# One chunk of 64 tokens a slab in place of two of 32, with the thin products beside the low-rank value product

## The chip, the cores and the metric

One core of a Trainium2 chip runs the whole kernel. TensorE multiplies matrices, VectorE and ScalarE work elementwise and empty PSUM (the memory TensorE writes to, eight banks), GpSimd works elementwise and issues indirect DMAs, SyncE issues the other DMAs. The metric is the time of one execution on the device in microseconds (us); the kernel before takes 496.62 us (median of three runs, 496.48 to 498.25).

## The reference, cut to what matters

A one-layer language model tower on 4 x 512 tokens with 256 channels: token embedding, an RWKV-7 style mixer with 4 heads of 64 channels, and a mixture of 8 experts of which each token takes the best one.

```
h = table[tokens] + bias
x = layernorm(h); xx = previous token's x - x             # six mixes x + xx * x_r, x_w, ...
r, k, v = xr @ Wr, xk @ Wk, xv @ Wv
w = decays from tanh(xw @ w1) @ w2;  a = sigmoid(a0 + xa @ a1 @ a2);  g = sigmoid(xg @ g1) @ g2
v = v + (v - v) * sigmoid(v0 + xv @ v1 @ v2)
kk = normalised(k * k_k);  k = k * (1 + (a - 1) * k_a)
for each token:  S = S * w + (S @ -kk) (kk * a)^T + v k^T;   y = S @ r      # per head, 64 x 64
y = groupnorm(y) * ln_w + ln_b + (r * k * r_k).sum() * v
h = h + (y * g) @ Wo
n = layernorm(h);  e = argmax(n @ w_red @ wg^T)
h = h + score * (gelu(n @ W1[e] + b1[e]) @ W2[e] + b2[e])
```

## The kernel before, in words

Everything is float32. The 2048 tokens are worked in 8 slabs of 256 columns. A slab holds 64 tokens of each of the 4 batches, as two chunks (`CH = 2`) of `L = 32` tokens; the 128 partitions hold the four batches, a quarter of 32 rows each. The recurrence over tokens is done by chunks: within a chunk all token pairs are products of keys, queries and decays under a triangular mask, and only the state goes from chunk to chunk.

The steps of a slab have names, and each engine goes through the same list of names in program order: `turns()` reads `ORDER` (step and the number of slabs it runs ahead) for turns -3 to 6, and then `LAST`, which writes out the end of slab 7, the routing (`G.` for the first 6 slabs, `H.` for the rest), fill-in matmuls (`U.n`, the identity times itself, `UNITS`) and the 23 sorted expert tiles (`T.`). Waits between engines are semaphores. So the list is the order of every queue; an instruction waits for its semaphores, and all behind it on its engine wait with it.

The steps that the change touches:
- `P.k`, `P.r` (`headed`, L959), `P.v`, `O.out` (`by_token`, L966): projections of 256 columns. `P.norm` (L1062), `P.wup`, `P.g` (L971), `P.lg` (L1047), `P.lwa`, `P.vga`: norms and the low-rank products.
- `P.lv` (L1011, L1012): the low-rank value product (32 columns of the array) and beside it, at column 64, 8 columns of expert logits of the embedding. `R.e` (L1019) turns these 8 columns back to tokens. `P.rt` (L1067): the sums r * k * r_k per head, 2 columns a product. `Z.l` (L1027): the logits of the mixer's output, 8 columns a product; VectorE then takes the best expert.
- `P.cum` (L1056, L1057): running sums of the log decays over the two chunks; ScalarE turns them into decays (`P.decay`); VectorE multiplies them in (`P.ar`, `P.kP`, `P.bP`).
- `P.M` (L1087): masks of keys against queries, 64 products of tile 64x32, which VectorE masks and copies out in `P.masks` (L665 to L672), together with the start of the inverse.
- `Q.X0`, `Q.T0` to `Q.X3`, `Q.T3` (L1097 to L1147): the inverse of a unit triangular 32x32 matrix per batch, head and chunk, by doubling: 32 products of 32x32 each, and between them an operation of VectorE (mask) or two (add, transpose).
- For each of the two chunks `Q.W` (L1155 to L1173, L1228 to L1247: products with the values and the state), `Q.A` (L1180, L1189: solve), `Q.S` (L1196 to L1220, L1269 to L1294: new state and outputs). ScalarE copies between W and A and between A and S (L492 to L501), VectorE adds to the state (L709, L712).
- `O.sq`, `O.red`, `O.yn`, `O.zT`, `O.out`, `O.add`: norm of the outputs, gate, output projection, residual.

After slab 6 SyncE stores the rows and scalars (`keep`) and loads an expert's first weights per sorted tile (`load_w`); GpSimd fetches the rows of a tile (L378) and scatters its result (L370). All second weights `W2` are loaded near the start (L265, eight DMAs). One expert tile is `T.x` (L1365, transposes), `T.h` (L1378, 8 products of 128 columns), `T.o` (L1391, 4 products of 256 columns). Each float32 product is recorded as two matmuls in the trace, a transpose as one.

## Time and profile before

| | |
|---|---|
| median of 3 runs | 496.62 us (496.48 to 498.25) |
| the profiled execution (its span) | 497.2 us |
| TensorE busy, matmuls | 443.8 us (89%), 10801 records |
| VectorE busy | 306.6 us (62%) |
| ScalarE busy | 202.4 us (41%) |
| GpSimd busy | 167.8 us (34%) |
| mean granted clock of TensorE | 0.93 of full speed |
| first matmul / first inverse round of slab 0 / of slab 7 | 17.1 / 56.4 / 343.9 us |
| first matmul of an expert tile / end of the last | 387.3 / 487.7 us |

How to read it: the timeline lists instructions by start time, merged when alike; a busy time of a pipelined matmul contains its latency, so the time of a group of matmuls is read from its start to the start of the next group. The granted clock is 1.00 for 2.4 GHz and 0.50 for 1.2 GHz. Idle time of an engine that is not the bound costs nothing.

### The profile page before, as it was taken

What the parts mean: (1) busy time and instruction counts of PE and PEld (TensorE: products, weight loads), DVE (VectorE), ACT (ScalarE), POOL (GpSimd) and SP (SyncE); (2) the same over time, 40 slices, a digit from 0 to 9 for tenths busy, and PEclk for the clock granted to TensorE, in tenths of its full rate; (3) what the DMA queues carried; (4) which work ended last, traced back from release to release, by engine and by line L of the source; (5) the groups of instructions that cost most, each with busy time, mean ns of one, the idle gap of its engine ahead of it and who ended that gap; (6) DMA issues with size and microseconds to landing.
All of it is one profiled execution on the core that took longest, in us unless ns stands there. A gap on an engine that the chain in (4) does not pass through costs nothing.

```text
span 497.2 us, 23727 instructions
## 1 busy us (share of the span) xinstructions
PE 443.8 (89%) x10801; PEld 361.0 (73%) x10801; DVE 306.6 (62%) x775; ACT 202.4 (41%) x420; POOL 167.8 (34%) x153
## 2 busy tenths in 40 slices
PE   0568999999999999999999999899878899999991
PEld 0446778787778768776876787788657788999981
DVE  2647778495588379369747945855573673545441
ACT  1275664672374375256338415612101631222220
POOL 4744433153150423215133401521202207554321
PEclk9996999997997999699799979969998999999997
DMA  8860000000000000000000000000052329666410
GB/s 269 326 234 2 3 5 4 4 5 3 26 5 3 25 5 4 3 26 4 3 25 5 5 24 5 4 4 25 5 148 92 86 60 316 223 203 197 134 44 21
DMA packets 14015, 32.13 MB, mean 65 GB/s; under 512 B 4121, under 2 KB 7068, under 8 KB 13788
## 3 DMA queue, kind: packets, MB, share of 16 engines
q1 hardware_dynamic: 10908, 22.44, 13.7%
q0 software_dynamic: 3008, 8.19, 5.1%
q8 instruction: 85, 1.39, 1.1%
q14 instruction: 14, 0.11, 0.1%
HBM read 25.47 MB, written 5.15 MB: 62 GB/s over the span
## 4 chain that ended last, share of the span: by engine, by line
PE 64%; issue 12%; DVE 9%; POOL 8%; ACT 4%; DMA 2%; DVEq 0%; POOLq 0%; ACTq 0%
PE ps L959 8%; PE ps L966 6%; POOL out L370 4%; PE ps L1087 3%; POOL arena L378 3%; PE ps L971 3%; PE ps L978 2%; PE ps L1228 2%; PE ps L1311 2%; PE ps L1062 1%; PE ps L1039 1%; DVE arena L592 1%; PE ps L1155 1%; PE ps L1027 1%; PE ps L1067 1%
## 5 line engine op out<-in xcount | busy, mean ns | idle before, releaser
L592 DVE SCALAR_TENSOR_TENSOR arena<-arena 128x256 f32<-128x256 f32 x96 | 48.4, 553 | 5.2 <-PE ps L1012 4.2
L1391 PE MATMUL ps<-arena 128*128 x184 | 44.0, 381 | 2.5 <-ACT arena L549 0.9
L1378 PE MATMUL ps<-arena 128*128 128x128 f32 x368 | 45.6, 277 | 0.5 <-issue 0.5
L1378 PEld LDWEIGHTS ps<-arena 128*128 128x128 f32 x368 | 43.1, 192 | 3.9 <-issue 3.7
L959 PE MATMUL ps<-arena 128*128 128x256 f32 x128 | 44.0, 505 | 0.8 <-DVE arena L592 0.8
L549 ACT ACTIVATE arena<-arena 128x512 f32<-128x512 f32 x23 | 14.5, 631 | 65.8 <-DVE arena L906 65.8
L370 POOL DMA_INDIRECT out<-arena x23 | 22.6, 981 | 49.2 <-DVE arena L918 48.6
L1391 PEld LDWEIGHTS ps<-arena 128*128 128x128 f32 x184 | 33.1, 190 | 7.2 <-issue 3.5
L378 POOL DMA_INDIRECT arena<-kept,arena x23 | 22.8, 993 | 44.8 <-DVE arena L849 30.8
L959 PEld LDWEIGHTS ps<-arena 128*128 128x128 f32 x128 | 31.4, 257 | 8.0 <-issue 1.7
L966 PE MATMUL ps<-arena 128*128 128x256 f32 x128 | 33.1, 403 | 0.0
L321 POOL TENSOR_TENSOR arena<-arena 128x512 f32<-128x512 f32 x8 | 8.4, 1044 | 64.8 <-ACT arena L435 64.8
L342 POOL TENSOR_TENSOR arena<-arena 128x512 f32<-128x512 f32 x8 | 10.2, 1271 | 57.6 <-ACT arena L464 57.6
L395 ACT ACT_TABLE_LOAD x22 | 28.2, 1283 | 1.0 <-PEq L1461 0.8
L914 DVE TENSOR_TENSOR arena<-ps,arena 128x256 f32<-128x256 f32 x23 | 9.8, 425 | 28.5 <-PE ps L1391 26.6
L966 PEld LDWEIGHTS ps<-arena 128*128 128x128 f32 x128 | 24.1, 198 | 4.3 <-issue 0.7
L733 DVE TENSOR_TENSOR arena<-ps,arena 128x512 f32<-128x512 f32 x8 | 5.5, 690 | 34.2 <-PE ps L966 34.2
L906 DVE TENSOR_TENSOR arena<-ps,arena 128x512 f32<-128x512 f32 x23 | 15.9, 691 | 13.7 <-PE ps L1378 13.7
L989 PE MATMUL ps<-arena 128*128 128x128 f32 x32 | 5.7, 304 | 20.1 <-ACT arena L412 17.1
L318 POOL TENSOR_TENSOR arena<-arena 128x512 f32<-128x512 f32 x8 | 8.7, 1092 | 40.3 <-DVE arena L603 40.2
L422 ACT COPY arena<-ps 128x512 f32<-128x512 f32 x8 | 4.7, 586 | 38.8 <-PE ps L959 38.8
L989 PEld LDWEIGHTS ps<-arena 128*128 128x128 f32 x32 | 3.7, 151 | 22.8 <-issue 22.8
(312 smaller groups left out, 1106.1 us busy)
## 6 DMA issues: line engine op xcount, KB each, us to landing
arena<-W SPq DMA_DIRECT2D x23, 514.0 KB, 4.7
arena<-W SPq DMA_DIRECT2D x8, 512.0 KB, 8.7
kept<-arena SPq DMA_DIRECT2D x8, 256.0 KB, 3.2
arena<-W SPq DMA_DIRECT2D x4, 256.0 KB, 4.9
arena<-b SPq DMA_DIRECT2D x1, 1024.0 KB, 15.5
arena<-consts SPq DMA_DIRECT2D x1, 820.0 KB, 5.4
arena<-kept,arena POOLq DMA_INDIRECT x23, 4.6
out<-arena POOLq DMA_INDIRECT x23, 2.5
```

The source lines that it names most:

```text
L370: pool.indirect_dma_start(out=out[:, :], out_offset=bass.IndirectOffsetOnAxis(ap=(rows_u if i < FIRST else out_u)[:, i:i + 1], axis=0), in ...
L378: pool.indirect_dma_start(out=x_s[q % XB], out_offset=None, in_=kept[0:1 + 128 * (T1 if q < FIRST else TILES), :], in_offset=bass.Indirect ...
L395: A.preload_act_table_set(name)
L549: A.activation(hT[i % 2], h_pre[i % 2], ACT.Gelu).then_inc(s["act_ok"], 1)
L592: last = V.scalar_tensor_tensor(out=mix[j % 3][:, p, :], in0=xx[:, p].rearrange("p b t -> p (b t)"), scalar=mixed_by[MIXES[j]][:, p:p + 1] ...
L906: V.tensor_tensor(h_pre[b], ps[:, 2 + b, :].rearrange("p (m t) -> p m t", m=HC), W1_s[i % WB][:, 2 * HID:2 * HID + HC].unsqueeze(2).broadc ...
L959: last = mul(pair(ps[:, bank, :], h2), w[:, kt, h2 * 128:(h2 + 1) * 128], src[:, kt, :], start=kt == 0, stop=kt == 1)
L966: last = mul(ps[:, bank, c * C:(c + 1) * C], src[:, kt, c * 128:(c + 1) * 128], w[:, kt, :], start=kt == 0, stop=kt == 1)
L971: last = mul(ps[:, bank, c * C:(c + 1) * C], src[0:rows, c * 128:(c + 1) * 128], w[0:rows, :], start=True, stop=True)
L1087: last = mul(ps[quarter(b), bank, u * 2 * L:(u + 1) * 2 * L], chunk(src, h // 2, c)[half(hp), quarter(b)], ar[par][half(hp), h // 2, c, b, ...
L1378: last = mul(ps[:, 2 + b, m * 128:(m + 1) * 128], W1_s[i % WB][:, p * HID + m * 128:p * HID + (m + 1) * 128], x_sT[b][:, p, :], start=p == ...
L1391: last = mul(ps[:, 1, b * C:(b + 1) * C], hT[b][:, m, :], W2_sb[:, bass.ds(e * (HC * C) + m * C, C)], start=m == 0, stop=m == HC - 1)
```

## The change

A slab becomes one chunk of 64 tokens for each batch. Batch b = 2c + e has its 64 tokens on partition half e and its channels in column block c; tokens, masks and constants are laid out for that. The mask products `P.M` become `P.Mb` and `P.Mk`, 16 products of tile 64x64 with 128 columns each, one after the other through the same two PSUM banks, so that `P.Mk` waits until VectorE has copied `P.Mb` out (`P.nb`; `P.mk` copies the other). The triangular matrices are 64x64: four doubling rounds work on their two 32x32 diagonal blocks as before (`P.t0` folds the two column halves together), and a fifth round, `Q.X4` and `Q.T4`, 16 products each, gives the block beside them; GpSimd (`Q.T3`) and VectorE (`Q.T4`) put the 64x64 matrix together. There is one `Q.W`, `Q.A`, `Q.S` a slab, in tiles of 64x64, and one state addition.

`P.lv` now has four products in four column groups of 32: the low-rank value product, the logits of the mixer's output of an earlier slab, the logits of the embedding, and the sums r * k * r_k; `R.e` transposes all 128 rows at once and VectorE takes each part. `P.rt` alone stays for slab 7, `Z.l` for slabs 5 to 7. `P.cum` needs no product across chunks. `UNITS` is empty and no `U.n` stands in `LAST`. Five of the eight `W2` blocks are loaded at the start (`HELD`), three after the last slab's masks, since they lie where the mixer's buffers were. ScalarE's table is asked for at every step that needs one. All steps stand in a new order.

The rows below are those of the programs in order of issue: line, operation, tile, partitions by columns written, how often.

TensorE, before, from the sums of `P.rt` to `P.M` of the next slab (one chunk's A and S between, L978 are transposes of keys, L959 is `P.k`):

```order
L1067 MATMUL ps<-arena 128x2 x4
L1019 MATMUL ps<-arena 128x8 x2
L1180 MATMUL ps<-arena 32x64 x16
L1189 MATMUL ps<-arena 64x64 x8
L978 MATMUL ps<-arena 128x128 x4
L1196 MATMUL ps<-arena 64x64 x8
L1202 MATMUL ps<-arena 32x64 x8
L1209 MATMUL ps<-arena 64x64 x8
L1214 MATMUL ps<-arena 64x64 x8
L1220 MATMUL ps<-arena 32x64 x8
L959 MATMUL ps<-arena 128x256 x4
L1087 MATMUL ps<-arena 32x64 x64
```

TensorE, after, the same place (L1007 is `P.k`, L1072 `R.e`, L1225 T4, L1151 Mb and then Mk, L1259 and L1269 A, L1277 and L1283 S, L1026 transposes of keys):

```order
L1007 MATMUL ps<-arena 128x256 x4
L1072 MATMUL ps<-arena 128x128 x2
L1225 MATMUL ps<-arena 32x32 x16
L1151 MATMUL ps<-arena 64x128 x16
L1259 MATMUL ps<-arena 64x64 x16
L1269 MATMUL ps<-arena 64x64 x16
L1151 MATMUL ps<-arena 64x128 x16
L1277 MATMUL ps<-arena 64x64 x16
L1283 MATMUL ps<-arena 64x64 x16
L1026 MATMUL ps<-arena 128x128 x8
```

The sums and the 8-row transposes are gone from this place, A and S of the only chunk stand around Mk, and both transposes to tokens follow S.

VectorE, before, from the masks to the mask of X0 (L712, L715 the state; L592 a mix; L675 X0):

```order
L665 TENSOR_TENSOR arena<-ps,arena 128x512
L667 TENSOR_TENSOR arena<-arena 128x256
L668 TENSOR_TENSOR arena<-ps,arena 128x512
L670 TENSOR_TENSOR arena<-arena 128x256
L672 STREAM_TRANSPOSE arena<-arena 128x256
L712 TENSOR_TENSOR arena<-ps,arena 128x2x2x128
L715 TENSOR_TENSOR arena<-arena 128x512
L592 SCALAR_TENSOR_TENSOR arena<-arena 128x256 x2
L675 TENSOR_TENSOR arena<-ps,arena 128x256
```

VectorE, after (L690 the mask of Mb, L706 that of Mk, L751 and L754 the state, L757 the norm's sums, L710 X0):

```order
L690 TENSOR_TENSOR arena<-ps,arena 128x1024
L696 TENSOR_TENSOR arena<-arena 128x512
L698 TENSOR_TENSOR arena<-arena 128x256
L700 TENSOR_TENSOR arena<-arena 128x256
L702 STREAM_TRANSPOSE arena<-arena 128x256
L706 TENSOR_TENSOR arena<-ps,arena 128x1024
L751 TENSOR_TENSOR arena<-ps,arena 128x2x2x128
L754 TENSOR_TENSOR arena<-arena 128x512
L635 SCALAR_TENSOR_TENSOR arena<-arena 128x2
L636 SCALAR_TENSOR_TENSOR arena<-arena 128x2
L757 TENSOR_REDUCE arena<-arena 128x8
L710 TENSOR_TENSOR arena<-ps,arena 128x256
```

The masks are twice as wide and one step longer, and the norm's sums now stand ahead of X0's mask.

The end, before (TensorE, from the first list of expert rows L1342 to the counts of the second list, L1336 and L1337; L1275 and L1294 outputs of slab 7, L1357 rows of a tile, L1391 T.o, L1365 T.x, L1378 T.h):

```order
L1342 MATMUL ps<-arena 128x128 x12
L1275 MATMUL ps<-arena 32x64 x8
L1294 MATMUL ps<-arena 32x64 x8
L1357 MATMUL ps<-arena 128x5
...
L1391 MATMUL ps<-arena 128x256
L1378 MATMUL ps<-arena 128x128 x8
L1365 MATMUL ps<-arena 128x128 x2
L1336 MATMUL ps<-arena 128x32
L1337 MATMUL ps<-arena 128x32
```

The counts stood behind the second T.h. The end, after (behind S of slab 7, L1283; L1014 O.out, L1332 the first list, L1347 its rows, L1292 and L1081 transposes and logits, L1355 T.x, L1326 and L1327 the counts, L1368 T.h):

```order
L1283 MATMUL ps<-arena 64x64 x16
L1014 MATMUL ps<-arena 128x256 x4
L1332 MATMUL ps<-arena 128x128 x12
L1347 MATMUL ps<-arena 128x5
L1292 MATMUL ps<-arena 128x128 x4
L1081 MATMUL ps<-arena 128x8 x4
L1014 MATMUL ps<-arena 128x256 x4
L1355 MATMUL ps<-arena 128x128 x2
L1326 MATMUL ps<-arena 128x32
L1327 MATMUL ps<-arena 128x32
L1368 MATMUL ps<-arena 128x128 x8
```

The counts moved ahead of the first T.h; no fill-in matmul stands between these rows, and slab 7 is finished ahead of the first expert matmul.

The diff, cut to its core:

```
+HELD = 5
...
-ORDER = """Q.X0:0 F.xn:2 P.norm:1 O.red:-1 Q.T0:0 E.norm:2 P.v:1 Q.X1:0 P.lv:1 Q.T1:0 P.lwa:1 F.xT:2 E.turn:2 O.yn:-1 N.st:-2
...
+ORDER = """O.zT:-1 F.xT:2 E.turn:2 Q.X2:0 F.xx:2 P.vga:1 E.out:1 Q.T2:0 P.wup:1 Q.W:0 P.key:1 Q.X3:0 F.stats:3 P.cum:1 Q.T3:0 P.decay:1 P.bP:1
...
-UNITS = [(4, 0), (4, 0), (3, 0), (3, 0), (2, 0), (2, 0), (3, 0), (2, 0), (9, 6), (2, 6), (5, 6), (5, 6), (5, 6)]
...
+LAST = """P.rt:7 Q.X2:7 Z.l:5 Z.c:5 Q.T2:7 P.q:7 G.dif:0 G.exp:0 G.cnt:0 Q.X3:7 O.zT:6 G.rank:0 Q.T3:7 G.score:0 Z.l:6 Q.X4:7 G.own:0
...
+UNITS = []
...
+        shared = at[0] + HELD * HC * C
+        W2_sb = carve(E * HC * C)
+        ffn_only = at[0]
+        at[0] = shared
...
-            for e in range(E):
+            for e in range(HELD):
...
-            sp.wait_ge(s["u_ok"], 4 * (SLABS - 1) + 1)
+            sp.wait_ge(s["qg_ok"], SLABS)
+            sp.wait_ge(s["mk_ok"], SLABS)
+            sp.wait_ge(s["u_ok"], 5 * (SLABS - 1) + 1)
+            for e in range(HELD, E):
+                sp.dma_start(W2_sb[:, e * HC * C:(e + 1) * HC * C], W2[e]).then_inc(s["w2_in"], 16)
...
+                elif step == "Q.T3":
+                    pool.wait_ge(s["t_ok"], 5 * i + 4)
+                    after(pool, "sa_ps", i)
+                    P.tensor_tensor(t_f.rearrange("p u (k t) -> p u k t", k=2), t_m.unsqueeze(2).broadcast_to([128, UN, 2, L]),
+                                    cst["own_half"].unsqueeze(1).unsqueeze(3).broadcast_to([128, UN, 2, L]), ALU.mult).then_inc(s["t_ok"], 1)
...
+                elif step == "P.nb":
+                    dve.wait_ge(s["m_ps"], 2 * i + 1)
+                    after(dve, "y_ps", i - 1)
+                    V.tensor_tensor(n_b[par], ps[:, 2:4, :].rearrange("p k (u x) -> p (k u) x", x=2 * SL),
+                                    cst["within"].unsqueeze(1).broadcast_to([128, UN, 2 * SL]), ALU.mult).then_inc(s["nb_ok"], 1)
...
+                    V.tensor_tensor(t_w, n_b[par][:, :, 0:SL], cst["pairs"].unsqueeze(1).broadcast_to([128, UN, SL]), ALU.mult).then_inc(s["t0_ok"], 1)
+                    dve.wait_ge(s["t0_ok"], 3 * i + 1)
+                    V.tensor_tensor(t_m, t_w[:, :, 0:L], t_w[:, :, L:SL], ALU.add).then_inc(s["t0_ok"], 1)
+                    dve.wait_ge(s["t0_ok"], 3 * i + 2)
+                    V.tensor_tensor(t_m, t_m, cst["eye"].unsqueeze(1).broadcast_to([128, UN, L]), ALU.add).then_inc(s["t0_ok"], 1)
...
+                elif step == "Q.T4":
+                    dve.wait_ge(s["t_ps"], 5 * i + 5)
+                    dve.wait_ge(s["t_ok"], 5 * i + 5)
+                    V.scalar_tensor_tensor(out=t_f[:, :, L:SL], in0=ps[:, 6, 0:UN * L].rearrange("p (u t) -> p u t", u=UN), scalar=cst["own_half"][:, 0:1],
+                                           in1=t_f[:, :, L:SL], op0=ALU.mult, op1=ALU.add).then_inc(s["tf_ok"], 1)
...
+                    if i >= 1:
+                        after(dve, "rtv_ok", i - 1)
+                        V.tensor_copy(rt.rearrange("p (c h) -> p c h", c=CH), turned[:, :, 96:96 + H]).then_inc(s["rt_ok"], 1)
+                    if i >= 3:
+                        earlier = slice((i - 3) * CH, (i - 2) * CH)
+                        dve.wait_ge(s["el_kept"], i - 2)
+                        V.tensor_tensor(logits[:, earlier, :], turned[:, :, 32:32 + E], emb_lg[:, earlier, :], ALU.add).then_inc(s["logits_ok"], 1)
...
                 elif step == "P.lv":
-                    pe.wait_ge(s["fold_ok"], 2)
+                    pe.wait_ge(s["fold_ok"], 2 if i == 0 else 3)
+                    after(pe, "zT_ok", i - 2)
+                    after(pe, "rk_ok", i)
+                    after(pe, "g_ok", i)
                     for kt in range(2):
                         mul(ps[0:32, 0, 0:NT], v1_sb[:, kt, :], mix[2][:, kt, :], start=kt == 0, stop=kt == 1)
-                        last = mul(ps[64:64 + E, 0, 0:NT], wl[:, kt, :], xT[:, kt, 1:CH + 1, :].rearrange("p c t -> p (c t)"), start=kt == 0, stop=kt == 1)
+                        mul(ps[32:64, 0, 0:NT], wol[:, kt, :], zT[:, kt, :], start=kt == 0, stop=kt == 1)
+                        mul(ps[64:96, 0, 0:NT], wl[:, kt, :], xT[:, kt, :], start=kt == 0, stop=kt == 1)
+                        last = mul(ps[96:128, 0, 0:NT], r_k_of[:, kt, :], pair(rk, kt), start=kt == 0, stop=kt == 1)
                     last.then_inc(s["lv_ps"], 1)
...
-                        last = nc.tensor.transpose(ps[:, 0, c * E:(c + 1) * E], el_T[64:64 + E, c * 128:(c + 1) * 128], ident[64:64 + E, 64:64 + E])
+                        last = nc.tensor.transpose(ps[:, 0, c * 128:(c + 1) * 128], thin[:, c * 128:(c + 1) * 128], ident)
...
-                        mul(pair(ps[:, 2, :], h2), sig_w[:, 0, h2 * 128:(h2 + 1) * 128], cst["tri"], start=True, stop=False)
-                        last = mul(pair(ps[:, 2, :], h2)[:, 128:256], sig_w[:, 1, h2 * 128:(h2 + 1) * 128], cst["tri"][:, 0:128], start=False, stop=True)
+                        for c in range(CH):
+                            last = mul(chunk(ps[:, 2, :], h2, c), sig_w[:, c, h2 * 128:(h2 + 1) * 128], cst["tri"], start=True, stop=True)
...
+                elif step in ("P.Mb", "P.Mk"):
+                    keys = step == "P.Mk"
+                    src = kP if keys else bP
+                    if keys:
+                        pe.wait_ge(s["kP_ok"], n)
...
+                    for turn in range(2):
+                        if turn:
+                            pe.wait_ge(s["m_half"], 2 * i + 1 + keys)
+                        for h2 in range(2):
+                            for e in range(2):
+                                for c in range(CH):
+                                    hp, b = (c + turn) % 2, 2 * c + e
+                                    h = 2 * h2 + hp
+                                    last = mul(ps[half(e), 2 + c, h * 2 * SL:(h + 1) * 2 * SL], pair(src, h2)[half(hp), b * SL:(b + 1) * SL],
+                                               ar[par][half(hp), h2, b, :], start=True, stop=True)
+                        if not turn:
+                            last.then_inc(s["m_half"], 1)
...
+                elif step == "Q.X4":
+                    pe.wait_ge(s["u_ok"], 5 * i + 5)
+                    for u in range(UN):
+                        for e in range(2):
+                            last = mul(ps[quarter(2 * e + 1), 6, u * L:(u + 1) * L], n_b[par][quarter(2 * e), u, L:SL], u_m[quarter(2 * e), u, :], start=True, stop=True)
+                    last.then_inc(s["x_ps"], 1)
+                elif step == "Q.T4":
+                    pe.wait_ge(s["x_ok"], 5 * i + 5)
+                    for u in range(UN):
+                        for e in range(2):
+                            q = quarter(2 * e + 1)
+                            last = mul(ps[quarter(2 * e), 6, u * L:(u + 1) * L], y_t[q, u, :], t_m[q, u, :], start=True, stop=True)
...
+                    for part, bank in ((0, 4), (1, 5)):
+                        for c in range(CH):
+                            for h in range(H):
+                                for e in range(2):
+                                    last = mul(ps[half(e), bank, c * C + h * HS:c * C + (h + 1) * HS], m_k[half(e), c * H + h, part * SL:(part + 1) * SL],
+                                               vc[par][half(e), c, half(h)], start=c == 0 and h == 0, stop=False)
+                        last.then_inc(s["w_half"], 1)
+                    after(pe, "s_ok", i)
+                    for across, part in ((1, 0), (1, 1), (0, 0), (0, 1)):
+                        pe.wait_ge(s["w_half"], 4 * i + 1 + part + 2 * (1 - across))
+                        for c in range(CH):
+                            for h2 in range(2):
+                                for e in range(2):
+                                    hp, b = (e + across) % 2, 2 * c + e
+                                    h = 2 * h2 + hp
+                                    last = mul(ps[half(e), 4 + part, c * C + h * HS:c * C + (h + 1) * HS], ar[par][half(hp), h2, b, part * SL:(part + 1) * SL],
+                                               state[half(hp), b, h2, :], start=False, stop=part == 0)
+                        if across:
+                            last.then_inc(s["w_half"], 1)
+                        elif part == 0:
+                            last.then_inc(s["w_ps"], 1)
...
+                            for e in range(2):
+                                last = mul(ps[half(e), 4, c * C + h * HS:c * C + (h + 1) * HS], t_f[half(e), c * H + h, :], w_s[half(e), c, half(h)], start=True, stop=True)
```

## Rows read from the trace of the kernel before

**Rows 1.** Windows: length, busy PE, PEld, DVE, ACT, POOL, clock, DMA, GB/s; by stretch.

```profile
56.40:92.80 36.40, 35.50 (x1245) 27.49 (x1244) 26.19 (x55) 20.01 (x40) 12.13 (x10) 1.00 0.02 5
...
343.90:387.30 43.40, 35.03 (x1109) 30.69 (x1097) 25.02 (x94) 6.83 (x20) 7.15 (x7) 0.96 0.26 79
387.30:487.70 100.40, 96.09 (x649) 86.17 (x649) 53.56 (x146) 27.70 (x53) 39.81 (x41) 1.00 0.48 153
...
92.80:133.90 41.10, 40.86 (x1269) 32.01 (x1269) 27.56 (x66) 20.99 (x43) 13.11 (x11) 0.92 0.04 11
...
sum 211.20, PE 206.64 PEld 161.86 DVE 143.29 ACT 106.78 POOL 64.79; mean PE 41.33 PEld 32.37 DVE 28.66 ACT 21.36 POOL 12.96
```

**Rows 2.** Windows around the first fall of the clock, in slab 1.

```profile
108.30:115.40 7.10, 6.86 (x223) 6.22 (x222) 6.93 (x24) 3.65 (x8) 1.04 (x1) 0.98 0.02 6
115.40:122.00 6.60, 6.60 (x100) 4.84 (x98) 3.68 (x9) 0.71 (x2) 2.44 (x3) 0.50 0.00 0
```

**Rows 3.** Timeline of TensorE, W of one chunk: start, us, line, tile, shape, records.

```profile
69.19 1.11 PE L1155 MATMUL ps<-arena 32*32 32x64 f32 x64
70.23 0.43 PE L1159 MATMUL ps<-arena 64*32 64x64 f32 x16
...
71.33 0.92 PE L1047 MATMUL ps<-arena 128*128 128x256 f32 x3
```

**Rows 4.** Timeline of TensorE, from P.rt to the masks of the next slab.

```profile
75.74 1.05 PE L1067 MATMUL ps<-arena 128*128 128x2 f32 x8
76.72 0.28 PE L1019 MATMUL ps<-arena 8*128 8x8 f32 x2
76.94 0.66 PE L1180 MATMUL ps<-arena 32*32 32x64 f32 x32
...
77.91 0.66 PE L978 MATMUL ps<-arena 128*128 128x128 f32 x4
...
80.23 2.00 PE L959 MATMUL ps<-arena 128*128 128x256 f32 x8
82.16 1.89 PE L1087 MATMUL ps<-arena 64*32 64x64 f32 x128
83.98 0.26 PE L1228 MATMUL ps<-arena 32*32 32x64 f32 x4
```

**Rows 5.** Timeline of TensorE, one round of the inverse.

```profile
56.43 0.75 PE L1097 MATMUL ps<-arena 32*32 32x32 f32 x64
57.12 1.12 PE L1062 MATMUL ps<-arena 128*128 128x512 f32 x2
```

**Rows 6.** Timeline of TensorE, running sums and logits.

```profile
108.94 0.70 PE L1056 MATMUL ps<-arena 128*128 128x256 f32 x2
...
110.36 0.96 PE L1027 MATMUL ps<-arena 128*128 128x8 f32 x8
```

**Rows 7.** Groups of VectorE by line and shape, slabs 2 to 5: busy, mean ns, idle.

```profile
L712 DVE TENSOR_TENSOR arena<-ps,arena 128x512 f32<-128x512 f32 x4 | 2.8, 694 | 11.7 <-PE ps L1288 11.7
...
L665 DVE TENSOR_TENSOR arena<-ps,arena 128x512 f32<-128x512 f32 x4 | 2.7, 682 | 0.0
...
L681 DVE STREAM_TRANSPOSE arena<-arena 128x256 f32<-128x256 f32 x4 | 1.8, 448 | 0.1
```

**Rows 8.** Groups of ScalarE by line, slabs 2 to 5: its table loads.

```profile
L395 ACT ACT_TABLE_LOAD x8 | 10.3, 1283 | 0.1
```

**Rows 9.** Timeline of TensorE, the end of the last slab and the lists.

```profile
352.56 1.11 PE L1125 MATMUL ps<-arena 32*32 32x32 f32 x64
...
387.27 2.03 PE L1378 MATMUL ps<-arena 128*128 128x128 f32 x16
...
408.36 0.37 PE L1357 MATMUL ps<-arena 128*128 128x18 f32 x2
```

**Rows 10.** Window, a stretch of expert tiles.

```profile
445.00:465.00 20.00, 20.00 (x140) 18.23 (x139) 9.99 (x21) 4.45 (x10) 10.97 (x11) 1.00 0.68 206
```

**Rows 11.** The page's DMA issues: size, us to landing.

```profile
arena<-W SPq DMA_DIRECT2D x8, 512.0 KB, 8.7
```

547 lines of the change are left out of this document (226 added, 321 removed).

## The prediction, before any run of the changed kernel

> **What bounds the kernel now.** I read the busy times by stretch first. From the first round of the matrix inverse of slab 0 (56.4 us) to that of slab 7 (343.9 us) TensorE has nearly no gap: 35.50 of 36.40 us in slab 0, and over the five regular slabs 206.64 of 211.2 us, so 41.33 us of work in a period of 42.24 us; VectorE is busy for 28.66 us of it, ScalarE for 21.36, GpSimd for 12.96 [rows 1]. The main loop is bound by TensorE, so TensorE's instructions are what the sum counts. Two stretches differ: from 343.9 to 387.3 us (the last slab and the first routing) TensorE waits for chains, and from 387.3 to 487.7 us it works through 23 sorted expert tiles [rows 1].
>
> Next the granted clock by stretch. In slab 1 it is 0.92 on the mean [rows 1]: it was still 0.98 from 108.3 to 115.4 us and 0.50, the lower of the two levels, from 115.4 to 122.0 us [rows 2]. Slabs 1 to 6 have one such fall each, all at that place of the program; the first stands here. So a period holds about 0.08 x 42.24 = 3.4 us that only the lower clock costs, and the work at the full clock is 41.33 - 3.4 = 37.9 us.
>
> The clock fell while TensorE was busy for 6.86 of 7.10 us [rows 2], so no idle gap led to it; what stood there were thin products (8 and 2 columns) and tiles of 32 rows. The Trainium skill (TensorE: Matmul & The Clock Gate, "Why this matters for your kernels") puts a drop of the clock down to stretches without matmuls. By that rule the loop before would have kept its full clock, which the row denies; for the loop after it gives the full clock and the same sum as below, while the row leaves room for a rival.
>
> Then the timeline of TensorE, start to start, gives the price of each group of one shape.
>
> **TensorE, part by part, per slab at the full clock.** Each matmul is two records.
> - W (products with values and state). One chunk takes 70.23 - 69.19 = 1.04 us and then 71.33 - 70.23 = 1.10 us [rows 3], two chunks 4.28 us. The mask products, 128 records of 64 columns over four tiles at once, take 1.82 us from 82.16 us to the next group (their row says 1.89) [rows 4]: 14.2 ns each, 57 ns within one tile. After, W is 128 records of 64 columns in tiles of 64x64, of which two have work at a time: 128 x 57 / 2 = 3.65 us. Bounds: 1.8 (four at once) and 7.3 us (one at a time); I take the middle, since the rows show distinct tiles running together. -0.6 us.
> - A and S (solve, new state, outputs). 80.23 - 76.94 = 3.29 us a chunk, less about 0.6 for the transposes between (0.66 by their row), which stay [rows 4]: 2.70, two chunks 5.4 us. After: 64 records on two tiles (1.82 us) and 64 on four (0.91 us), 2.7 us; bounds 1.8 and 5.5. -2.7 us.
> - Mask products. 1.82 us before; after, 64 records of twice the columns over four tiles, again 1.82 us, but each half of Mb and Mk now waits for its own first half to drain, about 0.25 us twice. +0.5 us; bounds 0 and +2.3 (two tiles at once).
> - Inverse. X and T keep their shapes: 57.12 - 56.43 = 0.69 us for 64 records [rows 5], of which 64 x 28.5 / 4 = 0.46 us streams and 0.23 us is the changeover of shape. The new X4 and T4 have 32 records on two tiles each, 0.69 us each. +1.4 us; bounds +0.7 and +2.2.
> - Thin products. The sums for r_k (76.72 - 75.74 = 0.98 us) [rows 4] and the logits (0.96 us) [rows 6] leave the loop from slab 1 and up to slab 4; they stand in the column groups beside the low-rank value product. That product keeps its time if four column groups run together, as the mask products' four do; +0.9 us if only two did. The turn back becomes two 128-wide transposes, +0.1. In all -1.8 us.
> - The running sum of decays takes 110.36 - 108.94 = 1.42 us [rows 6] for 768 columns, and has 512 after: -0.4 us.
> - Neighbours of one shape now stand together (both transposes to tokens; g and r; O.out and lg; k and R.e): four changeovers of 0.23 us, -0.9 us.
> Sum: -0.6 - 2.7 + 0.5 + 1.4 - 1.8 - 0.4 - 0.9 = -4.5 us, so 33.4 us of work.
>
> **VectorE and ScalarE.** The two masks are 128x1024 each where one of 128x512 took 682 ns [rows 7]; I take 1.2 us each (between 0.68 and 1.36), +1.1 us. Folding the two column halves adds a 256-wide add and widens the pairs product, +0.7. The fifth round adds a transpose (448 ns [rows 7]) and an add like it, +0.9. One of two state additions (694 ns [rows 7]) goes, -0.7; the copies after R.e add 0.2. VectorE: 28.66 + 2.2 = 30.9 us. It has cover in the period, but not everywhere: from Mb on it does the first mask, four small steps, the second mask and the state addition in that order, 1.2 + 0.69 + 3 x 0.45 + 1.2 + 0.69 = 5.1 us (the three steps of 256 columns like the transpose), while TensorE has A, Mk, S and the transposes, about 4.4 us. Mk waits for the first mask (its banks), A for the last part of the inverse, and X0 for the state addition (its bank); queued behind X0 is all of TensorE. I count 0.6 + 0.2 + 0.7 = 1.5 us of waits a slab; bounds 0 and 5.1. The period is then 33.4 + 1.6 = 35.0 us.
>
> ScalarE loads its tables four times a slab where it did twice, 1283 ns each [rows 8]: 21.36 + 2.6 = 24 of 35 us. The load ahead of the decays lies after the copy of W's result, under X3 and the running sum; without that cover it costs 1.3 us a slab. GpSimd's one more product a slab (T3) is hidden: 12.96 + 1.1 of 35 us, and T4 comes about 5 us later.
>
> **The sum, in the profile's own time.**
> - To X0 of slab 0: 56.4 us before. r_k's sums (0.98 us), g (about 1 us, half of r) and r (1.93 us, like k from 80.23 to 82.16 us [rows 4]) no longer stand ahead, the wait of Mk and the table loads come in with about 2 us: 54.5.
> - Slab 0: 36.4 [rows 1], without the logits' gain 33.
> - Five regular periods: 5 x 35.0 = 175, before 211.2.
> - Slab 6 up to X0 of slab 7: 343.9 - (92.8 + 211.2) = 39.9 before [rows 1]; after, k and the input transposes have no later slab to serve: 31.5.
> - X0 to X2 of slab 7: 352.56 - 343.9 = 8.7 [rows 1, 9]; the fill-in matmuls between go: 7.
> - X2 to the first expert matmul: 387.27 - 352.56 = 34.7 [rows 9]. One chunk's W, A, S leaves the chain; a fifth round and a W of 3.65 us come in; VectorE's routing steps stay. Without fill-ins TensorE has gaps, and I give 3 us to the lower clock: 38; bounds 28 and 44.
> - Expert tiles: 100.4 us [rows 1]. One tile is 26 records, and 140 records take 20 us [rows 10], so 23 tiles need about 85; some 15 are lost, most of it since the second list of rows is ready only at 408.36 us [rows 9], 21 us after the first expert matmul. In the new order its counts stand ahead of the first tile, and its rows behind the second: 92; bounds 88 and 100. Three of the eight experts' second weights are loaded behind the last masks instead of at the start; 512 KB landed 8.7 us after their issue [rows 11], so three take at most 26 us, under the 38 us above, and would add up to that without this cover.
> - After the last matmul: 497.2 - 487.7 = 9.5, as before.
> 54.5 + 33 + 175 + 31.5 + 7 + 38 + 92 + 9.5 = 440.5 us. The profiled execution, 497.2 us, stands 0.6 us above the median of the runs, so I predict **440 us**.
>
> **Rivals.**
> - The clock still falls once a slab. For it: rounds X and T remain on a quarter of the array, X4 and T4 use less, and waits come in. Against it: slab 0 has clock 1.00 [rows 1] with the same small tiles but without the logits; the thin products are what leaves, and W, A, S and the masks use half the array or all of it. Price 3.4 us in six slabs: 461 us.
> - VectorE becomes the bound: the 5.1 us chain and its queue in order are late more often. For it: 30.9 of 35 us is 88%, and a wait at the head of its queue holds up all behind it. Against it: the fill between X and T still covers most rounds. With a period of 38 us, 7 x 3 = 21 us more: 461 us. The Trainium skill says the same (TensorEngine Tiling, "PSUM Bottleneck"): tiling speeds the products up, emptying PSUM not, and that may be the next bound. Here the rows keep VectorE under TensorE by 2.5 us of work.
> - Slower: the 64x64 tiles do not run together. Then W costs 3.65 us more, A and S 2.7, the masks 1.8, X4 and T4 0.9: 9.1 us a slab, 64 us in seven, 504 us. It decides from 8.4 us a slab on. Against it: four tiles of 64x32 take 14.2 ns a record.
>
> **How the numbers follow.** Forecast 0.62 (its own range 427 to 453, from +-1.5 us a period and +-8 at the end), lower clock 0.20, VectorE 0.12, tiles one at a time 0.04, something between that comes out even 0.02. About 0.5% is what a measurement of this kernel can tell from no change. Faster 0.94, within it 0.02, slower 0.04. The range 425 to 468 takes in the first three cases with some room and leaves out the fourth.
>
> **What would show it.** Right: X0 of slab 0 to X0 of slab 7 in about 240 us; clock 1.00 in the middle of the loop; W near 3.65 us; waits of 1 to 2 us a slab at Mk, A and X0, all released by VectorE; the second list within 10 us of the first expert matmul. Wrong: W above 5 us (tiles), a fall of the clock in each slab, VectorE over 90% busy in the loop with TensorE waiting in most rounds, or more than 44 us between X2 and the first expert matmul.

## The result, and the profile after

The changed kernel takes 449.59 us (median of four runs, 447.96 to 451.45) against 496.55 us before: a ratio of 0.906, 95% interval 0.902 to 0.911. The forecast was 440 us, in a range of 425 to 468. The profiled execution has a span of 446.4 us and took 448.2, so 1.8 us lie around the span.

First the windows by stage, as in [rows 1] (length, busy PE, PEld, DVE, ACT, POOL, clock, DMA, GB/s): slab 0, the five regular slabs in one row, slab 6, the last slab to X2, from there to the first expert matmul, and the expert tiles.

```profile
53.20:87.44 34.24, 31.52 (x989) 25.44 (x989) 28.30 (x55) 22.32 (x40) 13.05 (x10) 1.00 0.02 4
87.44:263.47 176.03, 168.87 (x5001) 137.60 (x5002) 160.68 (x333) 116.57 (x219) 72.04 (x59) 1.00 0.04 11
263.47:297.42 33.95, 31.94 (x988) 25.69 (x989) 27.77 (x57) 19.71 (x35) 13.42 (x11) 1.00 0.04 12
297.42:305.13 7.71, 6.16 (x268) 5.33 (x268) 6.22 (x19) 1.10 (x3) 4.62 (x4) 0.83 0.02 4
305.13:340.05 34.92, 29.12 (x597) 26.60 (x597) 24.19 (x111) 5.87 (x17) 9.22 (x9) 0.74 0.47 148
340.05:436.99 96.94, 91.36 (x606) 83.22 (x606) 49.96 (x127) 23.22 (x47) 39.31 (x40) 0.98 0.50 156
```

The regular period is 176.03 / 5 = 35.2 us where [rows 1] had 42.2, and its clock is 1.00 where slab 1 had 0.92. Of the 7.0 us, 4.1 are less work at the full clock (33.8 us for 37.9) and 3.4 the price of the lower clock that is gone; 0.5 us more waiting goes against them (1.4 us for 0.9). TensorE is busy for 33.8 us of the period and VectorE for 32.1: by busy time the kernel has moved from one full engine to two that are nearly full. Put beside the terms of the forecast:

| stretch | forecast | measured |
|---|---|---|
| to X0 of slab 0 | 54.5 | 53.2 |
| slab 0 | 33 | 34.2 |
| five periods | 175 | 176.0 |
| slab 6 | 31.5 | 34.0 |
| X0 to X2 of slab 7 | 7 | 7.7 |
| X2 to the first expert matmul | 38 | 34.9 |
| expert tiles | 92 | 96.9 |
| behind the last matmul | 9.5 | 9.4 |
| sum | 440.5 | 446.4 |

Of slab 1, the timeline of TensorE (start, us, line, shape, records; the tile is rows*columns of the array). The low-rank value product in four column groups comes first, then W, and then Mb, A, Mk and S up to the transposes to tokens.

```profile
95.07 0.38 PE L1062 MATMUL ps<-arena 128*32 128x256 f32 x1
95.08 0.40 PE L1063 MATMUL ps<-arena 128*32 128x256 f32 x1
95.08 0.40 PE L1064 MATMUL ps<-arena 128*32 128x256 f32 x1
95.09 0.40 PE L1065 MATMUL ps<-arena 128*32 128x256 f32 x1
...
96.07 0.75 PE L1184 MATMUL ps<-arena 32*32 32x32 f32 x64
...
102.94 1.91 PE L1236 MATMUL ps<-arena 64*64 64x64 f32 x58
...
106.47 0.75 PE L1205 MATMUL ps<-arena 32*32 32x32 f32 x64
...
115.97 1.42 PE L1151 MATMUL ps<-arena 64*64 64x128 f32 x32
117.22 1.03 PE L1259 MATMUL ps<-arena 64*64 64x64 f32 x29
...
118.83 1.42 PE L1151 MATMUL ps<-arena 64*64 64x128 f32 x32
120.06 0.65 PE L1277 MATMUL ps<-arena 64*64 64x64 f32 x32
120.54 1.11 PE L1283 MATMUL ps<-arena 64*64 64x64 f32 x32
121.58 1.09 PE L1026 MATMUL ps<-arena 128*128 128x128 f32 x8
```

The four products of a group start within 0.02 us of each other in these rows (0.04 in the later groups), and all four together take 96.07 - 95.07 = 1.00 us. In the kernel before, the value product with one thin product beside it took 62.56 - 61.57 = 0.99 us, so the two that were added cost nothing:

```profile
61.57 0.40 PE L1011 MATMUL ps<-arena 128*32 128x256 f32 x1
...
62.56 0.75 PE L1118 MATMUL ps<-arena 32*32 32x32 f32 x64
```

W takes 106.47 - 102.94 = 3.53 us for 128 records, 27.6 ns each, half of the 57 ns of one tile: two tiles have work at a time. A with the values' share of the state takes 1.61 us and S 1.52 us, Mb 1.25 and Mk 1.23 us; before, A and S took 5.4 us for two chunks, counted as twice the first, and the masks 1.82 us [rows 4].

Where TensorE waits in the five regular slabs (line, releaser: us in total, times, longest):

```profile
PE ps L1163 <- DVE arena L751: 3.8, 6, 1.0
PE ps L1212 <- DVE arena L737: 2.0, 4, 0.6
```

L1163 is X0, which waits for the state addition L751; the first of its six waits ends at 87.44 us, just ahead of the five slabs. L1212 is T3, which waits for the mask of X3's result, L737. Two more gaps, 0.6 us at T3 and 0.5 us at L1019 in slab 1, end with nothing that the profile shows. What VectorE does ahead of those two, and GpSimd at the same time:

```profile
103.47 1.56 DVE L658 TENSOR_TENSOR arena<-arena 128x512 f32<-128x512 f32 x1
104.96 1.75 DVE L660 TENSOR_TENSOR arena<-arena 128x512 f32<-128x512 f32 x1
106.63 0.68 DVE L662 SCALAR_TENSOR_TENSOR arena<-arena 128x512 f32<-128x512 f32 x1
...
121.14 1.19 DVE L706 TENSOR_TENSOR arena<-ps,arena 128x1024 f32<-128x1024 f32 x1
122.25 0.67 DVE L751 TENSOR_TENSOR arena<-ps,arena 128x512 f32<-128x512 f32 x1
```

```profile
103.22 1.27 POOL L331 TENSOR_TENSOR arena<-arena 128x512 f32<-128x512 f32 x1 [4.35 <-ACT arena L470]
104.57 1.60 POOL L333 TENSOR_TENSOR arena<-arena 128x512 f32<-128x512 f32 x1
```

Two things stand here that the experiments take apart: the state addition is queued behind the 1.19 us mask of Mk, and the two products of the key take 1.56 and 1.75 us while GpSimd is at work, the next operation, of the same size, 0.68 us after it.

### The profile page after: what moved, and what is told of

It is laid out like the page before. It is cut to its first block, busy times and chain, and to the rows that moved or that the text cites. A ratio compares the mean times of both kernels' runs of the same rounds, so it can differ in the third digit from the quotient of the medians.

```text
span 446.4 us, 19573 instructions
## 1 busy us (share of the span) xinstructions
PE 387.6 (87%) x8623; PEld 324.7 (73%) x8623; DVE 331.3 (74%) x786; ACT 213.6 (48%) x409; POOL 180.1 (40%) x161
## 4 chain that ended last, share of the span: by engine, by line
PE 37%; DVE 25%; issue 16%; POOL 9%; ACT 7%; DMA 3%; POOLq 0%; DVEq 0%; ACTq 0%
PE ps L1007 6%; PE ps L1014 5%; POOL out L381 4%; POOL arena L389 4%; DVE arena L613 3%; PE ps L1019 2%; DVE arena L690 2%; DVE arena L696 2%; DVE arena L706 2%; PE ps L1117 2%; PE ps L1236 2%; DVE arena L658 1%; PE ps L1163 1%; PE ps L1177 1%; PE ps L1170 1%
## 5 line engine op out<-in xcount | busy, mean ns | idle before, releaser
L613 DVE SCALAR_TENSOR_TENSOR arena<-arena 128x256 f32<-128x256 f32 x96 | 54.1, 611 | 2.2 <-PE ps L1065 1.9
L1368 PE MATMUL ps<-arena 128*128 128x128 f32 x368 | 46.4, 282 | 2.2 <-ACT arena L561 2.2
L1368 PEld LDWEIGHTS ps<-arena 128*128 128x128 f32 x368 | 45.0, 198 | 2.7 <-issue 2.3
L1381 PEld LDWEIGHTS ps<-arena 128*128 128x128 f32 x184 | 33.2, 190 | 8.3 <-issue 4.8
L1007 PE MATMUL ps<-arena 128*128 128x256 f32 x128 | 35.8, 429 | 2.4 <-DVE arena L613 2.4
L1007 PEld LDWEIGHTS ps<-arena 128*128 128x128 f32 x128 | 26.8, 215 | 6.9 <-issue 2.5
L1014 PE MATMUL ps<-arena 128*128 128x256 f32 x128 | 31.3, 385 | 0.6 <-DVE arena L803 0.4
L336 POOL TENSOR_TENSOR arena<-arena 128x512 f32<-128x512 f32 x8 | 8.7, 1092 | 56.1 <-ACT arena L482 56.1
L1014 PEld LDWEIGHTS ps<-arena 128*128 128x128 f32 x128 | 23.6, 190 | 7.5 <-issue 4.7
L955 DVE TENSOR_TENSOR arena<-ps,arena 128x512 f32<-128x512 f32 x23 | 15.9, 691 | 16.0 <-PE ps L1368 16.0
L331 POOL TENSOR_TENSOR arena<-arena 128x512 f32<-128x512 f32 x8 | 13.2, 1653 | 35.7 <-ACT arena L470 35.7
L1151 PE MATMUL ps<-arena 64*64 64x128 f32 x512 | 21.4, 281 | 3.6 <-DVE arena L690 1.4
L1151 PEld LDWEIGHTS ps<-arena 64*64 64x64 f32 x512 | 13.9, 131 | 8.9 <-PE ps L1151 5.2
L312 POOL DMA_INDIRECT arena<-table,arena x16 | 15.8, 986 | 9.2 <-DMA arena<-tokens 4.6
L344 POOL TENSOR_TENSOR arena<-arena 128x512 f32<-128x512 f32 x8 | 8.4, 1044 | 27.3 <-DVE arena L793 26.6
```

Of the source, the lines that this page charges most:

```text
L312: pool.indirect_dma_start(out=res[:, t, :], out_offset=None, in_=table[:, :], in_offset=bass.IndirectOffsetOnAxis(ap=ids[:, t:t + 1], axis ...
L613: last = V.scalar_tensor_tensor(out=mix[j % 3][:, p, :], in0=xx[:, p, :], scalar=mixed_by[MIXES[j]][:, p:p + 1], in1=xT[:, p, :], op0=ALU. ...
L955: V.tensor_tensor(h_pre[b], ps[:, 2 + b, :].rearrange("p (m t) -> p m t", m=HC), W1_s[i % WB][:, 2 * HID:2 * HID + HC].unsqueeze(2).broadc ...
L1007: last = mul(pair(ps[:, bank, :], h2), w[:, kt, h2 * 128:(h2 + 1) * 128], src[:, kt, :], start=kt == 0, stop=kt == 1)
L1014: last = mul(ps[:, bank, c * C:(c + 1) * C], src[:, kt, c * 128:(c + 1) * 128], w[:, kt, :], start=kt == 0, stop=kt == 1)
L1151: last = mul(ps[half(e), 2 + c, h * 2 * SL:(h + 1) * 2 * SL], pair(src, h2)[half(hp), b * SL:(b + 1) * SL], ar[par][half(hp), h2, b, :], s ...
```

## Experiments: what holds the clock

The forecast gave two reasons for a clock that stays up: the thin products leave the loop, and W, A, S and the masks use half the array or all of it. Five runs put them to the test.

**The thin products put back, in the changed kernel.**

```
-... Q.X4:0 P.k:2 R.e:1 Q.T4:0 N.st:-1 P.Mb:1 ...
+... Q.X4:0 D.l:0 P.k:2 R.e:1 Q.T4:0 D.r:1 N.st:-1 P.Mb:1 ...
```

D.l and D.r are the matmuls of the old logits and sums, into a bank that Mb overwrites.

> The changed kernel, with the thin products of the kernel before put back into the loop as extra work that nobody reads (8 records of 8 columns behind X4, 8 records of 2 columns behind T4, in slabs 1 to 6). Theory A (the thin products made the clock fall): the granted clock falls again once a slab, its mean goes from 1.00 to about 0.92, and the period from 35.2 to about 35.2 + 1.9 + 3.4 = 40.5 us; in all about 480 us. Theory B (the fall came from the tiles of 32 rows in W, A and S, which are gone): the clock stays 1.00, the period is 35.2 + 1.9 = 37.1 us, in all about 461 us.

463.5 us, and the clock is 1.00 in slabs 1 to 6; the five periods are 37.3 us on the mean. This is close to theory B's time, 461 us. At these places the thin products alone don't bring the fall back.

**Fewer thin products, in the kernel before.**

```
-for c in range(CH):
-    for h2 in range(2):
-        last = mul(ps[:, 1, ... 2 columns], chunk(rk, h2, c), r_k_of[:, 2 * h2:2 * h2 + 2], ...)
+last = mul(ps[:, 1, 0:UN], rk[:, 0:128], ident[:, 0:UN], start=True, stop=True)
```

(and the logits in the same way)

> The kernel before, with each group of four thin matmuls (logits, sums for r_k) replaced by a single one of as many columns, so that 4 of 16 records a slab are left; the sums and logits are then not the reference's. Theory A (thin products): the clock stays 1.00 in slabs 1 to 6, the period goes from 42.2 to 42.2 - 3.4 - 1.4 = 37.4 us, in all about 496.6 - 6 x 4.8 = 468 us. Theory B (tiles of 32 rows): the clock still falls once a slab, the period is about 40.8 us, in all about 488 us.

494.2 us; the kernel before beside it had 496.2 us in a spread of 485.6 to 507.4, so no gain can be told. Windows of its slabs 1 and 2, X0 to X0:

```profile
91.19:129.90 38.71, 37.00 (x1254) 28.67 (x1253) 27.53 (x66) 21.01 (x43) 13.12 (x11) 1.00 0.04 11
129.90:172.19 42.29, 39.94 (x1253) 30.75 (x1252) 29.02 (x71) 21.60 (x45) 13.12 (x11) 0.92 0.04 10
```

Slab 1 keeps its clock, and its period is 1.3 us above theory A's; slabs 2 to 5 fall as before (0.92 each), and slab 6 too (0.83). So the fall needs no more than a quarter of the thin products, and theory A as written falls. Whether they have a part in it isn't shown: one slab of one execution is little, as slab 1 also differs between executions of one program (below).

**Tiles of 32 rows put back, alone and with the thin products.**

```
+elif step == "D.s" and i >= 2:        # behind T4, ahead of Mb
+    for g in range(2):
+        for u in range(UN):
+            for b in range(B):
+                mul(ps[quarter(b), 2 + g, ...], n_b[1 - par][quarter(b), u, ...], vc[1 - par][quarter(b), ...], ...)
```

> The changed kernel with extra work that nobody reads: 128 records in tiles of 32x32 with 64 columns, as the kernel before had them in W, behind T4 in slabs 2 to 7. Theory B (tiles of 32 rows made the clock fall): the clock falls once a slab to a mean near 0.92, the period goes from 35.2 to about 35.2 + 1.8 + 3.4 = 40.4 us, in all about 449.6 + 6 x 5.2 = 481 us. Theory C (neither they nor the thin products alone do it; it takes the two together, or a wait with them): the clock stays 1.00, the period is 37.0 us, in all about 461 us.

> The changed kernel with both kinds of extra work, the thin products behind X4 and T4 and the 128 records of 32x32 tiles right after them. Theory B and C both expect the clock to fall here, to a mean near 0.92: period 35.2 + 1.9 + 1.8 + 3.4 = 42.3 us, in all about 492 us. Theory D (neither has to do with it): clock 1.00, period 38.9 us, in all about 472 us.

462.8 us and 475.5 us. The clock is 1.00 in slabs 0 to 6 of both; a window of the second, slab 3:

```profile
167.08:206.79 39.71, 38.37 (x1145) 31.65 (x1145) 31.99 (x72) 23.49 (x45) 14.65 (x12) 1.00 0.03 10
```

The small work adds about its own time and no more. B falls with the first run, and B and C fall with the second, where both had expected a fall: neither kind of small work, nor the two together at this place, lowers the clock of the changed kernel.

**A wide product between the small ones, in the kernel before.**

```
-Z.l:-1 Q.T3:0 P.rt:1 R.e:1 Q.A0:0 ...
+Z.l:-1 Q.T3:0 P.rt:1 R.e:1 D.w:1 Q.A0:0 ...
```

> The kernel before, with 8 records of 128 rows and 256 columns that nobody reads put between the thin products and the first A of each slab (about 1.0 us of work a slab in seven slabs), and nothing else changed. Theory E (it is the run of thin products and small tiles with no wide product between them that ends in the lower clock): the clock stays near 1.00, the period goes from 42.2 to 42.2 - 3.4 + 1.0 = 39.8 us, in all about 482 us, faster by extra work. Theory F (what stands next to what doesn't matter): the clock falls as before, the period is 43.2 us, in all about 503 us.

Windows of its slabs 2 and 3:

```profile
137.98:179.73 41.75, 41.61 (x1273) 32.34 (x1272) 28.39 (x71) 21.52 (x46) 13.13 (x11) 0.96 0.04 10
179.73:220.16 40.43, 39.84 (x1273) 31.35 (x1273) 28.38 (x71) 21.49 (x46) 13.11 (x11) 1.00 0.04 11
```

Three of the five regular slabs keep a clock of 1.00, two have 0.96 where every one had 0.92 or less. It is not one lucky execution: over whole executions the mean granted clock was 0.953 to 0.968 in all ten, and 0.919 to 0.954 in thirteen of the kernel before beside them. Nothing was taken away, so what stands between the small steps matters, which is theory E's side of the question. The gain is smaller than it said: the periods are 41.0 us on the mean (with 1.0 us of extra work in each), not 39.8, and the time, 496.6 us, is the same as the kernel before within its interval (ratio 1.003, 0.997 to 1.009), since slab 0, which had no fall to lose, and the stretch behind the loop took 2.8 and 2.7 us longer.

What follows: the clock did stay up, as forecast, and neither of the two reasons given for it is borne out. The changed kernel also has k, the output and the gate's product between its last rounds, and tiles of twice the rows in W, A and S. Nor is it out of danger: in the run with fill-ins below, which leaves slab 1 as it is, the clock fell there once:

```profile
87.19:124.72 37.53, 35.42 (x1001) 29.02 (x1001) 31.93 (x62) 23.46 (x44) 14.65 (x12) 0.95 0.03 11
```

Which of the differences carries how much was not separated and stays open. Each run has one profiled execution, so a fall that comes in some executions only could have been missed in the runs that put small work back.

## Experiments: what sets the period now

**The state addition ahead of the mask of Mk.**

```
-... P.Mk:1 P.t0:1 P.mk:1 Q.S:0
+... P.Mk:1 P.t0:1 Q.S:0 P.mk:1
```

> The changed kernel, with VectorE's addition of the state ahead of the mask of Mk in its queue (two neighbouring steps of the order changed over). Theory A (X0 waits 0.4 to 1.0 us a slab only because the state addition stands behind that 1.2 us mask): X0's wait goes, the period falls by about 0.7 us, in all 5 us less than the changed kernel (about 444.5 us). Theory B (VectorE is the bound of this half of the slab, so the mask's time is only moved to the next wait): T0 or r waits instead, the period stays 35.2 us, the time about 449.5 us.

445.7 us (442.2 to 446.2), 3.9 us less than the changed kernel (448.0 to 451.5). X0 no longer waits; the wait at T3 stays (1.6 us in four slabs). Slab 4 of it:

```profile
192.56:226.94 34.38, 33.61 (x1002) 27.44 (x1001) 32.56 (x72) 23.26 (x45) 14.93 (x12) 1.00 0.04 11
```

Slabs 3 to 5 have 34.4 us each, 0.8 us less in the first two of them and 0.5 in the last; slabs 1 and 2 have 35.9 and 35.3 and gained nothing. Theory A, in three slabs of five; outside the five, slabs 0 and 6 gained 1.0 and 1.3 us.

**Half of ScalarE's table loads.**

```
-... P.decay:1 P.bP:1 O.out:-1 P.ar:1 P.lg:1 P.kP:1 ...
+... Q.W:0 P.lg:1 P.key:1 ... P.decay:1 P.bP:1 O.out:-1 P.ar:1 P.kP:1 ...
```

> The changed kernel, with the gate's first product (and ScalarE's sigmoid on it) ahead of the decays, so that ScalarE loads its tables twice a slab and not four times. Theory A (the loads are hidden, as the prediction counted them): ScalarE's busy time falls by 2 x 1.28 = 2.6 us a slab, the period stays within 0.3 us of 35.2, the time within 2 us of 449.6. Theory B (a load stands in the chain from the running sum over the decays to Mb): the period falls by about 1.3 us, in all about 9 us less, 440 us.

```profile
160.91:196.09 35.18, 33.73 (x1000) 27.39 (x1001) 32.85 (x72) 20.66 (x42) 14.63 (x12) 1.00 0.04 12
```

ScalarE's work falls from 23.3 to 20.7 us and the period stays at 35.2: the two added loads are hidden in the loop, as the forecast counted them. The whole is no faster, 452.9 us, 3.3 us above the changed kernel where theory A allowed 2: X0 of slab 0 starts 1.6 us later, slabs 0, 1, 2 and 6 take 0.3 to 0.4 us more each, and the last slab and the end 1 us more.

**W's records across the diagonal between the others.**

```
-for part, bank in ((0, 4), (1, 5)): ... m_k x vc
-for across, part in ((1, 0), (1, 1), (0, 0), (0, 1)): ... ar x state
+for c in range(CH):
+    for h in range(H):
+        last = keys(0, c, h)
+        if h % 2 == 0:
+            crossed = held(1, 1, c, h // 2)
+... keys(1, ...) with held(1, 0, ...) in its second half, then held(0, 1), held(0, 0)
```

> The changed kernel, with W's 32 records on the two tiles across the diagonal issued between the records on the diagonal ones, so that up to four tiles have work at a time. Theory A (64x64 tiles run together whichever they are, and TensorE is the bound): W goes from 3.53 us to about 96 x 57 / 2 = 2.74 us, the period from 35.2 to 34.4 us, in all about 443.5 us. Theory B (two tiles that write the same partitions take turns, or VectorE's waits take the gain up): W or the wait behind it stays, the time is within 2 us of 449.6.

449.0 us. W takes 175.89 - 172.74 = 3.15 us where theory A had 2.74 and the changed kernel 3.53; the period doesn't move:

```profile
172.74 0.27 PE L1236 MATMUL ps<-arena 64*64 64x64 f32 x2
...
175.89 0.39 PE L1205 MATMUL ps<-arena 32*32 32x32 f32 x24
```

```profile
157.86:193.04 35.18, 33.39 (x1000) 27.04 (x1001) 32.86 (x72) 23.33 (x44) 14.64 (x12) 1.00 0.04 11
```

Over the five slabs TensorE has 0.3 us less work each and as much more idle time. That is theory B, and it means that TensorE's work is not what sets the period. VectorE, at 32.86 us, seemed to be what binds.

**Less work for VectorE, and then for both.**

```
-V.tensor_tensor(xn, res[...], bias_rows..., ALU.add)      # VectorE, every slab
+dve.wait_ge(s["res_ok"], n)                               # from slab 3 on: GpSimd's sum is read
+ORDER: F.bias:3 (GpSimd) behind O.zT:-1
```

> The changed kernel with the state addition ahead of the mask of Mk, and from slab 3 on without VectorE's own addition of the token bias (GpSimd adds it already, one slab step earlier, and VectorE and ScalarE read its result): 0.68 us less of VectorE's work a slab. Theory A (from X2 to X0 VectorE is the bound of the changed kernel): T3's wait for VectorE goes, the period goes from 34.4 to about 33.8 us in the slabs that it reaches, in all about 442 us. Theory B (TensorE is the bound once X0 no longer waits): the period stays 34.4 us, in all about 445.7 us.

> As the run before it, with W's records on the tiles across the diagonal between the others as well (0.38 us of TensorE's work less a slab, which alone changed nothing). Theory A (both engines bind at once, so that only both together give something): the period falls by a further 0.3 to 0.4 us, in all about 439.5 us. Theory B (VectorE alone binds): no further change, in all as the run before it, 442 us.

445.9 and 445.0 us, and slabs 3 to 5 have 34.4 us in both, as with the state addition alone. The first fits its theory B, that TensorE binds; the second speaks against it, since less work on TensorE moved nothing either, and its own theory B had counted on a gain of the run before. The rows of VectorE and GpSimd in the second of these runs, slab 4, say why 0.68 us less bought nothing:

```profile
203.32 0.78 DVE L824 CAST arena<-arena 128x2 f32<-128x2 uint32 x1
...
207.77 1.26 DVE L667 TENSOR_TENSOR arena<-arena 128x512 f32<-128x512 f32 x1
208.96 1.75 DVE L669 TENSOR_TENSOR arena<-arena 128x512 f32<-128x512 f32 x1
```

```profile
202.81 1.27 POOL L327 TENSOR_TENSOR arena<-arena 128x512 f32<-128x512 f32 x1
207.21 1.28 POOL L334 TENSOR_TENSOR arena<-arena 128x512 f32<-128x512 f32 x1 [3.13 <-ACT arena L476]
208.56 1.60 POOL L336 TENSOR_TENSOR arena<-arena 128x512 f32<-128x512 f32 x1
```

A cast of two columns takes 0.78 us and ends at 204.10, when GpSimd's bias addition, moved to this place, ends at 204.08. VectorE's operation is held, and the profile counts that as its busy time. So 32 to 33 us of "busy" VectorE are partly waits for GpSimd, and an operation shifted over to GpSimd's time gives back what it saves.

**Three operations of GpSimd away.**

```
-P.tensor_tensor(v2nd[par], v, v, ALU.subtract)
-P.tensor_tensor(v2nd[par], v2nd[par], vgate, ALU.mult)
-P.tensor_tensor(v2nd[par], v2nd[par], v, ALU.add)
-A.copy(flat(v), ps[:, 3, :])
+A.copy(flat(v2nd[par]), ps[:, 3, :])
```

> The changed kernel with the state addition ahead of the mask of Mk, with W's records across the diagonal between the others, and without three of GpSimd's twelve operations a slab: v + (v - v) x gate is left out, and ScalarE writes v straight to where its result stood. In the run before this one VectorE's two products of the key took 1.26 and 1.75 us while GpSimd was at work, where such a product takes 0.68 us alone. Theory A (VectorE's operations on SBUF wait for GpSimd's, and so GpSimd sets the period of 34.37 us that the last three runs share): both products take 0.68 us, T3 no longer waits, the period goes to about TensorE's 33.4 us and 0.2 us of waits, in all about 5 x 0.8 + 2 = 6 us less than 445 us, 439 us. Theory B (something else holds the period at 34.37 us, since neither less work for VectorE nor for TensorE moved it): the period stays 34.37 us, in all 445 us.

```profile
172.48 0.65 DVE L650 TENSOR_TENSOR arena<-arena 128x512 f32<-128x512 f32 x1
173.05 0.68 DVE L652 TENSOR_TENSOR arena<-arena 128x512 f32<-128x512 f32 x1
```

```profile
156.42:189.75 33.33, 33.12 (x1001) 26.98 (x1000) 31.23 (x72) 23.27 (x45) 10.62 (x9) 1.00 0.04 12
```

The two products of the key are unchanged, and they take 0.65 and 0.68 us. T3 no longer waits for VectorE, the period is 33.33 us in slab 3 (33.9 and 34.1 in the next two, where TensorE has gaps that end with nothing the profile shows), and TensorE is busy for 33.12 of 33.33 us. 441.7 us, a ratio of 0.887 to the kernel before (0.882 to 0.891): theory A, with half of its gain in time. In slabs 1 and 2 the period stays at 36.0 and 34.8 us. The edit also makes the way of v to W shorter by GpSimd's steps; in the run before, no wait of W shows in slabs 3 to 5, so that is not what the period gained from.

## Experiments: the end

**Fill-in matmuls in the last slab.**

```
-UNITS = []
+UNITS = [(4, 0), (2, 0), (1, 0), (1, 0), (3, 0), (1, 0), (1, 0), (2, 0), (2, 0)]
-... P.v:2 Q.X1:1 P.vc:1 P.lv:2 Q.T1:1 ...
+... P.v:2 V.n:1 Q.X1:1 P.vc:1 P.lv:2 V.m:1 Q.T1:1 ...   # the last slab alone; seven more in LAST
```

> The changed kernel with 17 fill-in matmuls of 128 columns, that nobody reads, in the waits of the last slab, as the kernel before had them. Theory A (the fall of the clock to 0.50 from 302.7 to 322.5 us follows the waits ahead of X1 and T1, and costs what TensorE then takes twice as long for): the clock of that stretch is 1.00 and the stretch from X0 of the last slab to the first expert matmul goes from 42.6 to about 37 us, in all about 444 us. Theory B (the chain of routing steps on VectorE sets this stretch): the clock rises, the stretch stays within 1.5 us of 42.6 us, the time about 449 us.

In the changed kernel the clock falls in the last slab:

```profile
302.70:322.50 19.80, 18.73 (x491) 17.51 (x484) 15.21 (x78) 1.41 (x4) 6.38 (x6) 0.50 0.40 119
```

TensorE had waited 1.00 and 0.53 us just ahead of it. With the fill-ins it stays 1.00 until 308 us, is 0.50 to 314 us, and 0.86 on the mean from there to the first expert matmul. The stretch from X0 to that matmul is 341.84 - 298.79 = 43.1 us at a mean clock of 0.84, where it was 42.6 us at 0.76, and the time 451.1 us. What was won in clock bought nothing (the fill-ins also add work: 37.5 us of matmuls for 35.3), which is what theory B expects; that it is VectorE's routing steps that set this end was not tested apart.

## Why the prediction was right, and where not

**TensorE's work: right, term by term.** Against twice the first chunk, the base of the forecast, W came out at -0.75 us (forecast -0.6) and A and S at -2.3 (-2.7); with the second chunk as it was (2.27 us of W, 2.98 of A and S) it is -0.9 and -2.5. The masks are +0.66 (+0.5), X4 and T4 together 1.25 us (1.4), the thin products nothing beside the value product. 33.8 us of work against 33.4. The rival of tiles that don't run together is excluded by W's 27.6 ns a record.

**The bound: only in part.** The forecast let TensorE's work set the period and added waits. But 0.3 us less of that work left the period at 35.18 us, while a VectorE step in another place brought 34.37 us, and that with less work for GpSimd (and W's mixed records, which alone moved nothing) 33.33 us. So in the changed kernel the chain through VectorE's queue, which GpSimd holds up, set the period, and TensorE's work lies 1.4 us under it. Only with that chain shortened, in slab 3 of the run with three of GpSimd's operations away, is TensorE full (33.12 of 33.33 us).

**VectorE's waits: the size right, two of three places wrong.** TensorE is idle for (176.03 - 168.87) / 5 = 1.4 us a slab; the forecast counted 1.5 (its sum says 1.6, a slip of 0.1). It looked for it at Mk, A and X0. X0 was right and for the reason given, the state addition in VectorE's queue. Mk and A, with 0.8 us of it, hardly wait; T3 waits 0.4 us a slab, and the rest are gaps that VectorE doesn't end. That the total agrees is in good part luck.

**VectorE's work: mis-sized.** 160.68 / 5 = 32.1 us against 30.9. The new operations were priced from [rows 7], 682 to 694 ns for 512 columns, and the old ones counted as they were. The old ones grew. The mixes, in the view that groups VectorE's instructions by line over the five slabs (busy, mean ns):

```profile
L613 DVE SCALAR_TENSOR_TENSOR arena<-arena 128x256 f32<-128x256 f32 x60 | 36.2, 651 | 0.2
```

The same operation had a mean of 560 ns before, so 12 of them a slab make 1.1 us; the two products of the key grew too (1.56 and 1.75 us), and the run with less of GpSimd's work shows what holds such operations. The step that failed is "GpSimd's one more product a slab (T3) is hidden": GpSimd itself has time enough (72.04 / 5 = 14.4 of 35.2 us), but its operations hold VectorE's, a cost that the forecast put at nothing. The rival "VectorE becomes the bound" was therefore nearer than its 0.12, though its price of 3 us a slab did not come. The sentence of the Trainium skill that the forecast set beside that rival (TensorEngine Tiling, "PSUM Bottleneck") says that the emptying of PSUM may become the bottleneck. By the rows it is not that here: the operations of 256 columns that read PSUM kept their 0.42 us, and those with both inputs in SBUF grew.

**The clock: the result right, the reason not shown.** 1.00 in the loop, so the rival of 461 us is out. Put back into the changed kernel, thin products and small tiles left it at 1.00; with a quarter of the thin products left in the kernel before, five slabs of six still fell. As far as its reasons go, this part of the forecast was lucky, and 3.4 of the 7.0 us a slab hang on it.

**Slab 6: 2.5 us too little.** It has 31.94 us of work, 1.8 us less than a regular slab, for k and the input transposes, and 2.0 us of waits, 0.6 more. The forecast took 3.5 us off its period of 35.0 without showing of what.

**The last slab: 3.1 us too much.** The lower clock was charged with 3 us there. It came, for 19.8 us, and fill-ins that held the clock up for a part of that gained nothing.

**The expert tiles: 4.9 us too little, the largest miss.** From the timeline of TensorE, the first X2 and T.h, the second list's rows, the first tile of the even pace, the last product:

```profile
305.13 1.08 PE L1191 MATMUL ps<-arena 32*32 32x32 f32 x64
...
340.05 3.65 PE L1368 MATMUL ps<-arena 128*128 128x128 f32 x16 [2.25 <-ACT arena L561]
...
351.58 0.37 PE L1347 MATMUL ps<-arena 128*128 128x18 f32 x2
...
373.70 1.95 PE L1368 MATMUL ps<-arena 128*128 128x128 f32 x16
...
435.00 1.99 PE L1381 MATMUL ps<-arena 128*128 x8 [0.84 <-DVE arena L963]
```

The second list came 11.5 us behind the first expert matmul, as forecast (10), and 21 before [rows 9]; it saved 3.5 us and not 8. Eight tiles from 373.70 us on take 3.73 us each, and the seven ahead of them 33.65 us, 7.5 us over that pace: the first T.h runs at the lower clock (3.65 against 1.95 us), a later T.x waits 1.58 us for ScalarE's copy, and the second list's own products stand between. The last eight are 3.5 us over it. In the kernel before, the first six tiles took 33.5 us (387.27 to 420.76 us), 10.8 us over its own pace of 3.78 us. So a list that came 10 us earlier took 3.3 us off the slow start, and the rest has other causes. The step that failed is "some 15 are lost, most of it since the second list of rows is ready only at 408.36 us".

**From the profile to the median.** 5.9 of the 9.6 us missed lie in the profiled execution, the rest in where that execution stands. The forecast set a span, 497.2 us, beside a median of execution times. With 1.8 us around it, as after, the one before took about 499.0 us, 2.4 above its median; the one after stood 1.4 below.

## What to carry to other kernels

Count an operation of VectorE with both inputs in SBUF by what GpSimd does at that moment, and GpSimd's work by what it holds up: price it from a row of the same shape with GpSimd idle and from one with it busy, and keep both. When two engines come within a few per cent of each other, a further cut on either alone is worth nothing until the other's queue is read, and a constant period under different edits points to a third one. For a fall of the clock, a version with the suspect put back is cheap and can contradict a good story; here the amount of small work alone did not decide it.

## What the runs showed of the hardware

A VectorE operation with both inputs in SBUF is held while GpSimd works on SBUF, and is shown as longer, not as waiting: 1.56 and 1.75 us against 0.65 and 0.68 us once GpSimd's operations beside them were gone. In slabs 2 to 5 of the changed kernel the 23 additions and products of 512 columns that meet no operation of GpSimd take 0.68 to 0.69 us, the 16 that do 1.09 to 1.76. It is not every operation on SBUF: transposes of 256 columns, with one input there, take 0.45 us beside GpSimd (16) and alone (4), and additions and products of 256 columns from PSUM 0.39 to 0.43 us throughout. In slab 1, a transpose inside a GpSimd operation, and two mixes (0.95 us alone) behind it:

```profile
91.73 1.27 POOL L357 TENSOR_TENSOR arena<-arena 128x512 f32<-128x512 f32 x1
92.16 0.45 DVE L716 STREAM_TRANSPOSE arena<-arena 128x256 f32<-128x256 f32 x1
92.53 2.17 DVE L613 SCALAR_TENSOR_TENSOR arena<-arena 128x256 f32<-128x256 f32 x2
```

Of the operations with one input, the cast of two columns was held, 0.78 us. The Trainium skill (SBUF — State Buffer, "Who interferes with whom") has the two engines share a pair of ports, which one of them holds for a whole instruction. The cast that ends within 0.02 us of GpSimd's addition agrees with it.

Mixing records across the diagonal into W gave half of what the count of tiles promised, 3.15 us where 3.53 should have become 2.74. S's share of the state, on the same four tiles, took 120.54 - 120.06 = 0.48 us for 32 records, 15 ns each, so four can run together; what held W back was not tried.
